# Transformer layer with ternary feed-forward weights: codes a slot behind the clip, own rings, another down order, statistics over six heads

**Profiler page.** One profiled execution on the slowest core, in us unless ns is written; L12 is line 12 of the kernel. 1 busy time (PEld: TensorE's weight loads), 2 busy tenths in 40 slices (PEclk: granted clock), 3 DMA queues, 4 the chain that ended last, 5 costly groups with the idle time before them and its releaser, 6 DMA issues.

```text
span 2238.2 us, 36712 instructions; the slowest of 8 cores (2201.7 to 2238.2 us)
## 1 busy us (share of the span) xinstructions
PE 2057.6 (92%) x12537; PEld 1048.3 (47%) x12537; DVE 1289.6 (58%) x2135; ACT 974.6 (44%) x1249; POOL 218.5 (10%) x380
## 2 busy tenths in 40 slices
PE   3999999898999999989799999989998999899996
PEld 1545455454544545455444444444444444444442
DVE  3747666554544445453257886565656675666734
ACT  3733333245665656665523533352244334332521
POOL 0000000000010000000100111101111111111110
PEclk9999999899999999999999999999999999999998
DMA  8668877957678677995624446425842583357334
GB/s 195 187 148 254 244 227 232 237 158 200 204 200 225 194 198 202 247 250 148 170 105 150 165 146 198 139 79 198 281 142 103 175 281 129 118 166 272 104 132 151
DMA packets 126915, 411.36 MB, mean 184 GB/s; under 512 B 11632, under 2 KB 40336, under 8 KB 120464
## 3 DMA queue, kind: packets, MB, share of 16 engines
q0 software_dynamic: 51472, 195.08, 30.7%
q1 hardware_dynamic: 75264, 213.93, 30.3%
HBM read 379.60 MB, written 62.91 MB: 198 GB/s over the span
## 4 chain that ended last, share of the span: by engine, by line
PE 71%; DMA 14%; DVE 5%; issue 4%; ACT 3%; DVEq 2%; ACTq 0%; POOL 0%; SPq 0%; POOLq 0%
PE psA L1690 19%; PE psB L1378 15%; PE psB L1690 13%; PE psA L1604 6%; DMA t_sp<-tq 5%; DMA wbuf<-wffl 5%; PE psB L1387 5%; PE psB L1470 3%; PE psA L1451 3%; PE psB L1604 3%; DMA wst_u<-t_sp 2%; PE psT L1587 1%; DMA wv<-wvl 1%; ACT pt L1222 1%; DVE wst_c L827 1%
## 5 line engine op out<-in xcount | busy, mean ns | idle before, releaser
L1222 ACT ACTIVATE pt<-psA,negC 128x1024 bf16<-128x1024 f32 (+1 forms) x320 | 310.6, 978 | 216.0 <-PE psA L1451 138.1
L1690 PE MATMUL psA<-wst_u,q1a 128*128 128x512 fp8e4 x1152 | 262.9, 380 | 4.0 <-ACT sn L1345 3.0
L1387 PE MATMUL psB<-wv,y_fm 128*128 128x512 bf16 x1024 | 246.6, 388 | 19.3 <-ACT y_fm L1197 13.4
L1378 PE MATMUL psB<-y_fm,wk 128*128 128x512 bf16 x1024 | 241.0, 383 | 4.2 <-DVE nrm L789 2.2
L1470 PE MATMUL psB<-vg,pt 128*128 128x129 bf16 x2176 | 181.9, 223 | 67.7 <-ACT pt L1222 45.0
L1378 PE MATMUL psB<-y_fm,wq 128*128 128x512 bf16 x1024 | 241.9, 384 | 0.0
L1470 PEld LDWEIGHTS psB<-vg,pt 128*128 128x128 bf16 x2176 | 150.3, 99 | 153.0 <-issue 91.5
L673 POOL DMA_DIRECT2D wst_u<-t_sp x224 | 128.7, 577 | 715.1 <-PE psA L1690 693.3
L1451 PE MATMUL psA<-qh,kh 128*128 128x512 bf16 (+3 forms) x640 | 182.7, 356 | 0.0
L827 DVE TENSOR_REDUCE wst_c<-wbuf 128x1 f32<-128x1024 f32 x128 | 151.7, 1213 | 48.8 <-DMA wbuf<-wffl 48.4
L1690 PEld LDWEIGHTS psA<-wst_u,q1a 128*128 128x128 f16 x1152 | 112.5, 98 | 141.8 <-issue 8.7
(11 more groups left out here) (162 smaller groups left out, 2668.2 us busy)
## 6 DMA issues: line engine op xcount, KB each, us to landing
wbuf<-wffl SPq DMA_DIRECT2D x256, 512.0 KB, 5.9
wst_u<-t_sp POOLq DMA_DIRECT2D x224, 512.0 KB, 4.5
t_sp<-tq SPq DMA_DIRECT2D x32, 896.0 KB, 8.2
xt<-x SPq DMA_DIRECT2D x16, 1024.0 KB, 8.2
xr<-x POOLq DMA_DIRECT2D x16, 1024.0 KB, 6.7
out<-hb SPq DMA_DIRECT2D x16, 1024.0 KB, 6.6
wv<-wvl POOLq DMA_DIRECT2D x16, 512.0 KB, 16.1
wk<-wkl POOLq DMA_DIRECT2D x16, 512.0 KB, 9.4
```

Source lines behind the costliest of these rows:

```text
L1222: e.activation(out=p_t[g % 3][:, 0:w], in_=S2[g % 2][:, 0:w], func=ACT.Exp, bias=negC[:, hd:hd + 1], scale=1.0).then_inc(exp_done, 1)
L1378: mm = e.matmul(bank, w[:, c * 128:(c + 1) * 128], y1_fm[:, c * S + r * 512:c * S + (r + 1) * 512], start=(c == 0), stop=(c == DC - 1))
L1387: mm = e.matmul(bank, y1_fm[:, c * S + t * 128:c * S + (t + 1) * 128], wv[:, c * 512:(c + 1) * 512], start=(c == 0), stop=(c == DC - 1))
L1690: mm = e.matmul(bank, lhs[:, (8 * s + c) * 128:(8 * s + c + 1) * 128], wst[:, (i % NSL) * SLW + c * 512:(i % NSL) * SLW + (c + 1) * 512], ...
```

**Timings so far.**

| | before |
|---|---|
| time, median of 3 runs | 2240.69 us |
| lowest run | 2238.01 us |
| profiled execution: its time / span of its slowest core | 2239.82 / 2238.2 us |
| spans of the eight cores | 2201.7 to 2238.2 us |
| TensorE busy | 2057.6 us (92%) |
| VectorE / ScalarE busy | 1289.6 us (58%) / 974.6 us (44%) |
| mean DMA rate | 184 GB/s |
| mean granted TensorE clock, slowest core | 0.978 |

**Task.**

```python
def attention(X):                       # weights Wq, Wk, Wv, Wo, biases
    Q = (X @ Wq.T + bq).reshape(B, S, 16, 128) * scale
    K = (X @ Wk.T + bk).reshape(B, S, 16, 128) * scale
    V = (X @ Wv.T + bv).reshape(B, S, 16, 128)
    p = softmax(causal(einsum('bqhd,bkhd->bhqk', Q, K)))
    return einsum('bhqk,bkhd->bqhd', p, V).reshape(B, S, D) @ Wo.T + bo

def bitlinear(x, w):
    a = 127 / max(abs(x), axis=-1)      # 8-bit rows
    xq = clip(round(x * a), -127, 127) / a
    s = mean(abs(w))                    # one scale for a whole matrix
    wq = clip(round(w / s), -1, 1) * s  # ternary weights
    return xq @ wq.T

x = x + layernorm(attention(layernorm(x)))
h = square(relu(bitlinear(layernorm(x), w_up)))
x = x + layernorm(bitlinear(h, w_down))
```

**Modification.**

- Statistics run over six heads in place of five, and clips reach slot 13 of head 14 in place of slot 15 of head 13.
- A code unit is issued one slot behind its clip, after the exponential of that slot; the sums of a group come two slots behind its last clip.
- The read ring has five buffers in place of four. Codes and sums have rings of their own, and the three code matrices are stored as soon as they are there, the four sums in a second store.
- The second to fourth V weights are loaded in four pieces over nine slots in place of one burst.
- The third quarter of the output weights is loaded whole in slot 1 of head 15, in place of one piece each at three points of head 14 and at the start of head 15.
- In the down layer, product (2, 1) moves ahead of (5, 0), and (4, 1) ahead of (7, 0); the transposes, copies and sums of the second pair of tiles move up accordingly. For two of the eight items VectorE copies both halves.

```diff
-      + [(4, k, p) for k, p in ((1, 0), (2, 0), (4, 0), (1, 1), (6, 0), (5, 0), (2, 1), (7, 0), (4, 1),
+      + [(4, k, p) for k, p in ((1, 0), (2, 0), (4, 0), (1, 1), (6, 0), (2, 1), (5, 0), (4, 1), (7, 0),
                                 (6, 1), (5, 1), (3, 0))]
...
-Q2_STAGE_AT = {(51, 0): 0, (53, 1): 1, (54, 0): 2, (55, 1): 3, (55, 3): 4, (57, 2): 5, (59, 1): 6, (60, 1): 7}
-Q2_TR_AT = {(54, 1): 0, (56, 0): 1, (56, 1): 2, (57, 1): 3, (58, 0): 4, (60, 1): 5, (61, 1): 6, (62, 1): 7}
-Q2_DVE_AT = {(53, 0): 0, (55, 0): 1, (55, 2): 2, (56, 0): 3, (57, 1): 4, (60, 1): 5, (61, 1): 6, (62, 1): 7}
-Q2_ACT_AT = {(53, 0): 0, (55, 0): 1, (55, 2): 2, (55, 4): 3, (57, 0): 4, (60, 0): 5, (61, 0): 6, (62, 0): 7}
-Q2_CORR_AT = {(56, 1): 0, (61, 2): 1}
-Q2_SUM_AT = {(56, 2): (0, True), (58, 2): (0, False), (62, 2): (1, True), (62, 3): (1, False)}
+Q2_STAGE_AT = {(51, 0): 0, (53, 1): 1, (54, 0): 2, (55, 1): 3, (55, 3): 4, (57, 2): 5, (59, 1): 6, (60, 0): 7}
+Q2_TR_AT = {(54, 1): 0, (56, 0): 1, (56, 1): 2, (57, 1): 3, (58, 0): 4, (60, 0): 5, (61, 1): 6, (62, 0): 7}
+Q2_DVE_AT = {(53, 0): 0, (55, 0): 1, (55, 2): 2, (56, 0): 3, (57, 1): 4, (59, 2): 5, (60, 1): 6, (61, 1): 7}
+Q2_ACT_AT = {(53, 0): 0, (55, 0): 1, (55, 2): 2, (57, 0): 4, (60, 1): 6, (62, 0): 7}
+Q2_BOTH = (3, 5)
+Q2_CORR_AT = {(56, 1): 0, (60, 2): 1}
+Q2_SUM_AT = {(56, 2): (0, True), (58, 2): (0, False), (61, 2): (1, True), (61, 3): (1, False)}
...
+NWB = 5
-ST_SLOTS = 5 * NU
-TOT_AT = 5 * NU + 3
+ST_SLOTS = 6 * NU
+TOT_AT = 6 * NU + 3
...
+WV_AT = (0, 3, 5, 8)
...
-QUANT_AT = [j for j in range(QZ_FROM, 14 * NU - 4) if j % NU not in LAST]
+QUANT_AT = [j for j in range(QZ_FROM, 14 * NU + 14) if j % NU not in LAST]
...
+def groups_at(j):
+    return [u // 4 for u in quant_range(j) if u % 4 == 3]
...
-    wbuf = [at(f"wbuf{i}", 184320 + 4096 * i, WU) for i in range(4)]
-    tq = at("tq", 147456, 16 * WU, U8)
+    wbuf = [at(f"wbuf{i}", 184320 + 4096 * i, WU) for i in range(NWB)]
+    cb = at("cb", 147456, 8 * WU, U8)
+    tb = at("tb", 155648, 8 * WU, U8)
...
+        def b_store(g):
+            e.wait_ge(qz_done, 4 * g + 4)
+            c = (g % 4) * WU
+            b = (g % 2) * 4 * WU
+            e.dma_start(out=t_sp[g // 4, 0:3, :, c:c + WU].rearrange("o p f -> p o f"),
+                        in_=cb[:, b + WU:b + 4 * WU].rearrange("p (o f) -> p o f", f=WU)
+                        ).then_inc(b_spilled[g % 2], 16)
...
-            e.dma_start(out=t_sp[g // 4, :, :, c:c + WU].rearrange("o p f -> p o f"),
-                        in_=tq[:, b + WU:b + 8 * WU].rearrange("p (o f) -> p o f", f=WU)
+            e.dma_start(out=t_sp[g // 4, 3:7, :, c:c + WU].rearrange("o p f -> p o f"),
+                        in_=tb[:, b:b + 4 * WU].rearrange("p (o f) -> p o f", f=WU)
                         ).then_inc(t_spilled[g % 2], 16)
...
         for u in range(NWU):
-            e.wait_ge(qz_done, u + 1)
-            if u + 4 < NWU:
-                unit_load(u + 4, u % 4)
+            if u + NWB < NWU:
+                unit_load(NWU + NWB + u)
+            if u % 4 == 3:
+                b_store(u // 4)
             if u % 4 == 1 and u >= 4:
                 t_store(u // 4 - 1)
...
-                    if hd % 4 == 0 and hd // 4 < 3:
-                        wv_load(hd // 4 + 1)
+                if hd % 4 == 0 and hd // 4 < 3 and i in WV_AT:
+                    k = WV_AT.index(i)
+                    if k == 0:
+                        e.wait_ge(v_mm, NT * (hd // 4 + 1))
+                    else:
+                        e.wait_ge(s_mm, g + 1)
+                    wv_piece(hd // 4 + 1, k)
...
-                    if 12 <= (hq - 1) // 4 < 15:
-                        if hq - 1 == 4 * 14:
-                            quant_spilled()
+                    if 12 <= (hq - 1) // 4 < 14:
                         wo_load((hq - 1) // 4 - 12, (hq - 1) % 4)
...
+                if hd == 15 and i == 1:
+                    quant_spilled()
+                    for k in range(4):
+                        wo_load(2, k)
...
-                for u in quant_range(g - 1):
-                    if u % 4 == 3:
-                        quant_sums(u // 4)
                 for u in quant_range(g):
                     quant_unit(u)
+                for k in groups_at(g - 2):
+                    quant_sums(k)
...
             if u % 4 == 0 and g >= 2:
-                e.wait_ge(t_spilled[g % 2], 16 * (g // 2))
+                e.wait_ge(b_spilled[g % 2], 16 * (g // 2))
+                e.wait_ge(tt_done, g - 1)
             e.wait_ge(clip_done, u + 1)
...
                 if g + 1 < NG:
                     exp_unit(g + 1)
+                for u in quant_range(g - 1):
+                    code_unit(u)
                 for c in fill_halves(hd, i):
...
-                for u in quant_range(g):
-                    code_unit(u)
```

More of the change, by code:

```diff
@@ L295, in build_core @@
     bv_b = at("bv_b", 182272, 512)
-    wbuf = [at(f"wbuf{i}", 184320 + 4096 * i, WU) for i in range(4)]
-    tq = at("tq", 147456, 16 * WU, U8)
-    tq16 = tq[:].bitcast(U16)
+    wbuf = [at(f"wbuf{i}", 184320 + 4096 * i, WU) for i in range(NWB)]
+    cb = at("cb", 147456, 8 * WU, U8)
+    tb = at("tb", 155648, 8 * WU, U8)
+    cb16 = cb[:].bitcast(U16)
+    tb16 = tb[:].bitcast(U16)
     xt = [at("xt0", 98304, D), at("xt1", 106496, D), at("xt2", 184320, D), at("xt3", 192512, D)]
@@ L378, in build_core @@
     o_spilled = [sem(f"o_spilled{i}") for i in range(4)]
-    wu_ld = [sem(f"wu_ld{i}") for i in range(4)]
+    wu_ld = [sem(f"wu_ld{i}") for i in range(NWB)]
     wstat_red = sem("wstat_red")
@@ L388, in build_core @@
     tt_done = sem("tt_done")
+    b_spilled = [sem(f"b_spilled{i}") for i in range(2)]
     t_spilled = [sem(f"t_spilled{i}") for i in range(2)]
@@ L534, in sync_prog, with unit_load @@
         e.wait_ge(ln1_applied, NT)
-        def unit_load(u, ring):
-            g, k = divmod(u, 4)
+        def unit_load(v):
+            g, k = divmod(v % NWU, 4)
             c = (g % 4) * WU
[L539 to L547, removed]
+            if NWB <= v < NWU + NWB:
+                e.wait_ge(wstat_red, v - NWB + 1)
+            elif v >= NWU + NWB:
+                e.wait_ge(qz_done, v - NWU - NWB + 1)
+            e.dma_start(out=wbuf[v % NWB][:], in_=wffl[4 * (g // 4) + k, :, c:c + WU]).then_inc(wu_ld[v % NWB], 16)
+        def b_store(g):
[5 more added lines that the diff above has]
+                        ).then_inc(b_spilled[g % 2], 16)
         def t_store(g):
@@ L551, in t_store @@
             c = (g % 4) * WU
-            b = (g % 2) * 8 * WU
-            e.dma_start(out=t_sp[g // 4, :, :, c:c + WU].rearrange("o p f -> p o f"),
-                        in_=tq[:, b + WU:b + 8 * WU].rearrange("p (o f) -> p o f", f=WU)
+            b = (g % 2) * 4 * WU
+            e.dma_start(out=t_sp[g // 4, 3:7, :, c:c + WU].rearrange("o p f -> p o f"),
+                        in_=tb[:, b:b + 4 * WU].rearrange("p (o f) -> p o f", f=WU)
                         ).then_inc(t_spilled[g % 2], 16)
+        for v in range(NWU + NWB):
+            unit_load(v)
         for u in range(NWU):
-            e.wait_ge(qz_done, u + 1)
-            if u + 4 < NWU:
-                unit_load(u + 4, u % 4)
+            if u + NWB < NWU:
+                unit_load(NWU + NWB + u)
+            if u % 4 == 3:
+                b_store(u // 4)
             if u % 4 == 1 and u >= 4:
@@ L603, in gpsimd_prog, with wv_piece, bv_load @@
     def gpsimd_prog(e):
[L604 to L609, removed]
+        def wv_piece(g, k):
+            e.dma_start(out=wv[:, k * 2048:(k + 1) * 2048],
+                        in_=wvl[g, :, k * 2048:(k + 1) * 2048]).then_inc(wv_ld[k], 16)
+        def bv_load(g):
             if g >= 1:
@@ L648, in quant_spilled @@
             for k in range(2):
+                e.wait_ge(b_spilled[k], 16 * (NWU // 8))
                 e.wait_ge(t_spilled[k], 16 * (NWU // 8))
@@ L678, in gpsimd_prog @@
                allow_small_or_imprecise_dtypes=True).then_inc(iota_done, 1)
-        wv_load(0)
+        for k in range(4):
+            wv_piece(0, k)
+        bv_load(0)
         e.wait_ge(x_ld[2], 16)
@@ L695, in gpsimd_prog @@
                         e.wait_ge(pv_mm, 12 * NU)
+                if hd % 4 == 0 and hd // 4 < 3 and i in WV_AT:
[5 more added lines that the diff above has]
+                    wv_piece(hd // 4 + 1, k)
+                    if k == 3:
+                        bv_load(hd // 4 + 1)
                 if i in FIRST and hq >= 1:
                     o_store(hq - 1)
-                    if 12 <= (hq - 1) // 4 < 15:
-                        if hq - 1 == 4 * 14:
-                            quant_spilled()
+                    if 12 <= (hq - 1) // 4 < 14:
                         wo_load((hq - 1) // 4 - 12, (hq - 1) % 4)
@@ L825, in stat_unit @@
         def stat_unit(u):
-            e.wait_ge(wu_ld[u % 4], 16 * (u // 4 + 1))
-            e.tensor_reduce(out=wst_c[:, u:u + 1], in_=wbuf[u % 4][:], axis=AX, op=ALU.add,
```

(37 more changed lines are left out.)

**After the run.** The edit saved 2.8% of the run time.

| | before | after |
|---|---|---|
| median | 2238.62 us (8 runs) | 2176.87 us (8 runs) |
| ratio to before, 95% interval | | 0.9724 [0.9708, 0.974] |
| span of the slowest core in the profile | 2238.2 us | 2179.7 us |
| ScalarE busy | 974.6 us | 974.1 us |
| TensorE busy | 2057.6 us | 2039.6 us |

TensorE runs as many instructions as before. On the mean of the eight cores its idle time fell by 39.5 us (174.3 to 134.8) and its busy time by 17.2 us (2046.0 to 2028.8): the gain is idle time, and matmuls that ran faster.

A forecast was written before the change was run, and what follows sets the result against it. TensorE was taken to set the pace in attention, stalled by late exponentials and divisions, and to wait for weight loads in the down projection. -20 - 6 - 16 + 8 = -34 us, shaded to -30, gave 2210 us, range 2188 to 2235.

The forecast's parts named there:

- the gain in attention: Attention stage: some 20 us off TensorE's waits for the exponentials and perhaps 6 us off those for the division.
- The codes: Attention: codes a slot behind clips and early stores remove about half of TensorE's 43.1 us exponential waits, some 20 us.
- The statistics: Attention: spreading statistics over six heads thins VectorE's work, saving perhaps 6 us of TensorE's 22.6 us division waits.
- the number of quantizing slots hardly changes: Attention: the number of quantizing slots hardly changes, so quantizing itself gets no cheaper; no saving taken.
- The last head: End of attention: three more weight pieces in the GpSimd queue beside the output store cost about 8 us, nearly all exposed.
- The down order: Down projection: one more product between ring slot release and use takes 16 us off 21.4 us of weight-load waits.
- a reserve for VectorE's copies: Down projection: only 16 us taken, since waits for VectorE's copies, 7.4 us before, could grow.

**Why the prediction was wrong.**

The time fell by 62 us, to 2176.87 us, where 2210 us (2188 to 2235) was forecast: on the right side, but below the range. **The main cause of the gain is the path of ScalarE's codes in attention**: codes one slot behind their clips, and code buffers that come free with an early store of their own. With these put back (four read buffers, late stores, codes in the clip's slot; only the separate rings and the two stores to a group stayed) the kernel took 2205.9 us, 29.0 us more. The second cause is the order of the down layer, worth some 20 us: alone, in the kernel before, it gave 2218.1 us and shortened the ternary blocks by 23.2 us. A third part of the change, the later span of statistics and quantizing with the later load of the third output weights, costs 15.5 us: without it the kernel took 2161.34 us (ratio to before 0.9641 [0.9621, 0.9661], against 0.9724 [0.9708, 0.974] for the whole change).

**The step that failed** is the size of the gain in attention. The sum took half of TensorE's 43.1 us of waits for the exponentials, 20 us, and 6 us of its waits for the division, and put slower matmuls at nothing. On the mean of the eight cores, from the first exponential to the start of the last head, the waits for the exponentials fell from 35.5 to 5.3 us, all of TensorE's idle time by 34.3 us and its busy time, for the same instructions, by 13.9 us: 48.2 us together, where 26 were taken.

Laid end to end, the steps are: down order, 2238.6 to 2218.1 us (-20.5); code path, fifth buffer and V weights in pieces on the old span, 2218.1 to 2161.3 us (-56.8); later span, 2161.3 to 2176.9 us (+15.5).

**The codes: mechanism right, size wrong.** On the kernel's slowest core four fifths of the 43.1 us of waits for the exponentials went, not half: 8.7 us are left, and with codes in the clip's slot, late stores and four buffers they are 36.9 us. That these 28.2 us are nearly the 29.0 us of the run is partly chance. On the mean of the eight cores, up to the last head, the waits for the exponentials grew by 24.7 us in that run, TensorE's idle time by 21.6 and its busy time by 8.7, 30.3 us in all. Nor are such waits always paid in full: with the codes back in the clip's slot alone they grew by 18.9 us on the slowest core while the waits for the division fell by 10.0, and the kernel lost 7.4 us.

The two parts add up: late stores with four buffers cost 22.2 us (four buffers alone 4.6), codes in the clip's slot 7.4 us. It is the store that mattered more, although its wait on ScalarE was the shorter of the two in the kernel before, 60.8 against 94.1 us. A wait for the clip lasted at most 4.4 us, one for the store up to 8.4 us; that the length of the single wait made the difference is argued from this, no run changed it alone. In the kernel before, ScalarE stood still for 8.37 us behind such a store, and this followed on TensorE (start, us, engine, line, operation, tiles; idle time before it in brackets):

```profile
690.41 3.62 PE L1378 MATMUL psB<-y_fm,wq 128*128 128x512 bf16 x16
696.99 0.66 PE L1470 MATMUL psB<-vg,pt 128*128 128x129 bf16 x8 [2.96 <-ACT pt L1222]
...
698.40 3.10 PE L1378 MATMUL psB<-y_fm,wq 128*128 128x512 bf16 x8
...
702.07 1.89 PE L1378 MATMUL psB<-y_fm,wq 128*128 128x512 bf16 x8
```

The wait costs 2.96 us idle, and the first eight long matmuls after it take 3.10 us where eight took 1.89 us a little later: some 1.2 us more.

**The clock was not in the sum.** Over all cores the granted clock rose from 0.982 to 0.985, and to 0.990 without the later span. One minus that clock, times the mean span, is the time at stake: 39 us before (0.0176 x 2220), 21 us without the later span (0.0098 x 2148). So up to 18 of that kernel's 77 us are faster matmuls, and not waits by name. The busy time agrees: on the mean of the eight cores it fell by 19.1 us in that kernel, for the same instructions. In the rows above the granted clock was 1.00 before the wait, 0.59 from 698.40 to 701.40 us and 1.00 again from 702.07 us on; its two levels here are 1.00 and 0.50, 2.4 and 1.2 GHz. That it's the ended waits which raised the mean clock is argued from such rows; no run moved the clock alone. The Trainium skill, "TensorE: Matmul & The Clock Gate", Part 1, section "What's actually happening", says that "the default state is throttled, and activity releases the throttle"; the trace agrees, with the 0.59 right after 2.96 us of idling.

**The statistics: the step fell.** A saving of 6 us was put on TensorE's waits for the division, as statistics over six heads thin VectorE's work, and the two traces seemed to show much more, 27.7 us in heads 0 to 5. But with statistics over five heads again the kernel took 2175.4 us against 2176.9: the 10.8 us lost in heads 0 to 5 came back as 13.7 us in heads 6 to 13, where quantizing could begin a head earlier. Six heads only moved the crowding. TensorE's waits for the division did fall, from 23.3 to 15.9 us on the mean of the eight cores up to the last head, but with statistics over five heads again they were 16.6 us: something else shortened them, and which part of the change did stays open. That the number of quantizing slots hardly changes was foreseen rightly, but it holds only because quantizing ran on into head 14, and that has a price.

**The last head: right sign, another mechanism.** 8 us were forecast because three more weight pieces would lengthen the queue ahead of the output store. (The estimate, three fifths of the store behind five pieces, left out a bias load of 1024 KB that stood in the same queue.) The last head lost 13.6 us (30.4 to 44.0), but the store took 14.46 us against 13.51, hardly longer. It was issued later: 17.0 us after the head's first exponential against 3.8 us, both on the slowest core. The GpSimd queue first waits for the last store of the sums, before it may load the third weights into their place (rows of the changed kernel; start, us, engine, line, operation; idle time before in brackets):

```profile
1025.05 2.12 POOL L641 DMA_DIRECT2D wo<-wol  x4 [37.41 <-PE psB L1414]
...
1045.81 2.13 POOL L641 DMA_DIRECT2D wo<-wol  x4 [18.11 <-DMA t_sp<-tb]
1047.90 0.80 POOL L650 DMA_DIRECT2D o_sp<-ot  x1
```

The output store stands behind that wait in program order, so 18.11 us of waiting for a store of quantized weights delay the attention output, and TensorE waits 16.4 us for its reload. The forecast's own mechanism shows where that wait is short. With the codes back in the slot of their clip the last sums came a slot earlier (rows of that kernel):

```profile
1042.48 2.12 POOL L641 DMA_DIRECT2D wo<-wol  x4 [0.88 <-DMA t_sp<-tb]
1047.75 0.78 POOL L650 DMA_DIRECT2D o_sp<-ot  x1 [3.15 <-DVE ot L916]
1070.38 2.10 POOL L657 DMA_DIRECT2D obn<-o_sp  x4 [21.85 <-DMA o_sp<-ot]
```

There the store was issued 3.8 us after the head's first exponential, as before, but took 21.9 us where it took 11.9 us before (means of the eight cores), and the last head took 40.4 us. The longer queue alone costs some 10 us; in the whole change the wait stands in its place and costs 3.6 us more. With quantizing ended in head 13 and the third weights loaded from head 14 on, the last head took 29.4 us and TensorE waited 2.7 us.

**The down order: right mechanism, a term too small.** 16 us were taken from 21.4 us of waits for weight loads, with a reserve for VectorE's copies. All of the waits went and the copies' waits grew by only 1.0 us (7.4 to 8.4). The prediction took both late loads of a block as released one product ahead of their use; in the old order that holds for the weights of product (5, 0), while those of (7, 0) were released by the product just before. The blocks shrank by 22.5 us in the whole change and by 23.2 us with the order alone. In the kernel before, one such wait looked so:

```profile
1706.07 3.62 PE L1690 MATMUL psA<-wst_u,q2a 128*128 128x512 fp8e4 x16
...
1714.45 5.30 PE L1690 MATMUL psB<-wst_u,q2a 128*128 128x512 fp8e4 x16 [3.87 <-DMA wst_u<-t_sp]
```

Sixteen matmuls behind 3.87 us of waiting take 5.30 us where they take 3.62 us otherwise: 1.7 us more, which the term left out. The granted clock was 0.67 there and 1.00 before. On the mean of the eight cores the blocks lost 18.2 us of idle time and 4.2 us of busy time with the whole change.

What stays open: with the old span the code path, the fifth buffer and the V pieces gain 56.8 us, while on the later span putting back the codes' slot, the late stores and four buffers costs 29.0 us. By the stages (mean of the eight cores) heads 5 to 13, which quantize, give 42.2 us of the first figure, and 9.5 us come from heads 0 to 4, which run no codes, so there it is the fifth buffer or the V pieces. On the later span neither showed such a gain: the V weights in one burst made no stage of attention longer by over 1 us, and four buffers cost 4.6 us; on the old span they were not tried. And what the separate rings and the two stores to a group give was not measured, as no run took them back. The rest of the difference isn't taken apart further.

**What to carry to other kernels.**

When an in-order engine feeds TensorE, split the store that frees its buffer from later work and put the dependent instruction a step behind its producer: here undoing the remedy for the long, rare waits cost more than undoing that for the short, frequent ones, and where a wait reached TensorE slower matmuls came behind it. An idle time can then be worth more than its length, so put the slower matmuls into the sum. Don't read the gain of one stage as the gain of one part of a change that shifts work between stages; undo the part and look at all stages. And when a load moves later, look at what stands behind it in the same queue, above all behind a new wait.

**What was not expected of the hardware.**

Two waits of TensorE, of 2.96 and 3.87 us, cost it 1.2 and 1.7 us on top in slower matmuls (eight of 128x512 at 3.10 against 1.89 us, sixteen at 5.30 against 3.62 us), with a granted clock of 0.59 and 0.67 in place of 1.00. A store of 256 KB took 14.46 us behind four weight pieces of the same queue, where such stores took a median of 2.8 us in the second head. The Trainium skill, "DMA: Bandwidth & Descriptors", section "Two DMAs through the same engine are not ordered", says that within one queue of one DMA engine the descriptors start in order, though they are pipelined; the late store agrees with that.
